# Fetching every step's table rows with GpSimd, in a ring of six, in a graph attention kernel

## What was changed

GpSimd gathers all steps; SyncE only loads the rows of `src_in_block`. The separate sixth place becomes part of the ring, so that step q uses place q % 6. The functions that mapped steps to places, the list of rows for SyncE and its semaphores go away.

```diff
-        RING, LOB = 5, 2
-        PERIOD = 36 * QUADS_PER_CHUNK
-        STEP_ROWS = QUAD * PARTS
-        NSP = -(-NT // CHUNK) * QUADS_PER_CHUNK // PERIOD
-        slot = sb(lists, "gathered", [PARTS, RING + 1, QUAD, SLOT], f32)
-        sync_rows = sb(lists, "rows_for_sync", [NSP, STEP_ROWS], i32)
+        RING, LOB = 6, 2
+        slot = sb(lists, "gathered", [PARTS, RING, QUAD, SLOT], f32)
...
-            e.dma_start(sync_rows[:, :], slist[0:NSP * PERIOD * STEP_ROWS // 1, :].rearrange("(i s) u -> i (s u)", i=NSP)
-                        [:, (PERIOD - 1) * STEP_ROWS:PERIOD * STEP_ROWS]).then_inc(sync_list_loaded, 16)
...
-            e.wait_ge(sync_list_loaded, 16)
-            e.tensor_scalar(sync_rows[:, :], sync_rows[:, :], 8, None, ALU.logical_shift_right).then_inc(sync_rows_made, 1)
...
         def sync_steps(...):
...
-                i = q // PERIOD
-                if i < NSP:
-                    share = CHUNK
-                    r0 = (q % PERIOD // QUADS_PER_CHUNK - 2) * share
-                    if r0 == 0 and i:
-                        e.wait_ge(totalled, i * PERIOD)
-                    for r in range(max(r0, 0), min(r0 + share, STEP_ROWS), CHUNK):
-                        e.load(regs, sync_rows[i:i + 1, r:r + CHUNK])
-                        for m in range(CHUNK):
-                            row = e.snap(regs[m], min_val=0, max_val=N)
-                            p_ = (r + m) % PARTS
-                            e.dma_start(slot[p_:p_ + 1, RING, (r + m) // PARTS, 0:ROW],
-                                        table[bass.ds(row, 1), :]).then_inc(rows_by_sync[i % 4], 16)
...
         def gpsimd_steps(e, first, end, limit):
             for q in range(first, min(end, limit)):
-                if by_sync(q):
-                    continue
-                r = slot_of(q)
-                if pool_no(q) >= RING:
-                    e.wait_ge(totalled, pool_step(pool_no(q) - RING) + 1)
+                r = q % RING
+                if q >= RING:
+                    e.wait_ge(totalled, q - RING + 1)
...
         def vector_steps(...):
...
-                    r = slot_of(q)
+                    r = q % RING
                     e.wait_ge(queried, q + 1)
-                    wait_for_rows(e, q)
+                    e.wait_ge(gathered[q % RING], 16 * QUAD * (q // RING + 1))
```

More of the change, by code:

```diff
@@ L897, in gnn_program @@
         list_turned, list_out_vector, list_out_scalar, low_kept = sem("list_turned"), sem("list_out_vector"), sem("list_out_scalar"), sem("low_kept")
-        list_rows_made, sync_list_loaded, sync_rows_made = sem("list_rows_made"), sem("list_for_sync_loaded"), sem("rows_for_sync_made")
+        list_rows_made = sem("list_rows_made")
         lows_masked, lows_made, lows_stored = sem("lows_masked"), sem("lows_made"), sem("lows_stored")
@@ L982, in gnn_program @@
         gathered = [sem(f"gathered_{i}") for i in range(RING)]
-        rows_by_sync = [sem(f"rows_by_sync_{i}") for i in range(4)]
         lows_loaded = [sem(f"src_in_block_rows_loaded_{i}") for i in range(LOB)]
@@ L994, in gnn_program @@
         leave = {k: sem(f"pass_next_{k}") for k in ENGINES if k != "sync"}
-        pass_sems = [*gathered, *rows_by_sync, *lows_loaded, sums_cleared_vector, sums_cleared_scalar, onehots_made, onehots_T_made, query_summed, queried, added_qk, tanh_made,
+        pass_sems = [*gathered, *lows_loaded, sums_cleared_vector, sums_cleared_scalar, onehots_made, onehots_T_made, query_summed, queried, added_qk, tanh_made,
                      times_phi, scored, weights_made, weighted, totalled, accumulated, row_max, core_max, shift_made, eps_made, *steps_over.values()]
@@ L1001, in gnn_program @@
         TAIL = 5
[L1003 to L1020, removed]
-            if by_sync(q):
-                e.wait_ge(rows_by_sync[q // PERIOD % 4], 16 * STEP_ROWS * (q // PERIOD // 4 + 1))
-            else:
-                e.wait_ge(gathered[pool_no(q) % RING], 16 * QUAD * (pool_no(q) // RING + 1))
         def block_registers(e, name):
@@ L1051, in in_parts, with sync_steps @@
             more(SURE)
[L1053 to L1056, removed]
+        def sync_steps(e, first, end, limit):
             for q in range(first, min(end, limit), QUADS_PER_CHUNK):
@@ L1090, in gpsimd_landed @@
             for r in range(RING):
-                uses = len(range(r, pool_no(end), RING))
+                uses = len(range(r, end, RING))
                 if uses:
@@ L1180, in vector_steps @@
                 if 0 <= q < limit:
-                    r, k = slot_of(q), q % 2
+                    r, k = q % RING, q % 2
                     e.wait_ge(tanh_made, q + 1)
@@ L1408, in _ @@
             rounds, used_tiles = pass_count(e, "sync")
-            regs = block_registers(e, "sync_row")
             with e.Fori(0, rounds):
-                in_parts(e, lambda first, end, limit: sync_steps(e, regs, first, end, limit), used_tiles, None)
+                in_parts(e, lambda first, end, limit: sync_steps(e, first, end, limit), used_tiles, None)
                 over(e, "sync")
```

## The computation

```python
q = (X @ Wq)[src]
k = (X @ Wk)[dst]
e = jnp.tanh(q + k)
scores = e @ Wphi
exp_scores = jnp.exp(scores - jnp.max(scores))
denom = jax.ops.segment_sum(exp_scores, src, num_segments=N)
alpha = exp_scores / (denom[src] + 1e-09)
vy = (X @ Wy_w + Wy_b)[dst]
ve = e @ We
out = jax.ops.segment_sum(alpha[:, None] * (vy + ve), src, num_segments=N)
x = _layernorm(x + out)
```

## The kernel as it stood

| | before |
|---|---|
| median of 3 executions | 5701.3 us (5688.23 to 5705.91) |
| the profiled execution's own time | 5696.79 us |
| its span in the trace | 5695.0 us |
| VectorE busy | 4424.4 us (78%) |
| TensorE busy with matmuls | 3770.7 us (66%) |
| GpSimd busy | 3603.4 us (63%) |
| ScalarE busy | 2757.7 us (48%) |
| indirect gathers of table rows by GpSimd | 3276, from 1316.9 to 5577.8 us |
| rows fetched one by one by SyncE | 2560 |

### Its profile

How to read it: one execution, slowest core, us unless ns; L and a number is a source line. 1 busy time by engine, 2 the same in 40 slices (tenths; PEclk the granted TensorE clock), 3 DMA queues, 4 the chain that set the end, 5 groups by cost and what they waited for, 6 DMA issues and landing times. The chain is left out here.

```text
span 5695.0 us, 88097 instructions
## 1 busy us (share of the span) xinstructions
PE 3770.7 (66%) x19333; PEld 2781.9 (49%) x19333; DVE 4424.4 (78%) x9848; ACT 2757.7 (48%) x10901; POOL 3603.4 (63%) x3540
## 2 busy tenths in 40 slices
PE   7799999994565555655655555555655555555556
PEld 6555555553444444444444444444444444444446
DVE  7688888886777777777777777777777777777777
ACT  3688888883333343333433333333334333333336
POOL 1033333336777777777777777777777777777771
PEclk9866666666667776676677777767677677766677
DMA  2200000003333333333333333333333333333334
GB/s 84 69 5 4 4 4 4 4 4 105 102 103 101 102 102 102 104 103 103 103 104 102 104 99 102 103 103 103 103 103 104 102 98 103 103 102 101 102 94 106
DMA packets 283763, 477.87 MB, mean 84 GB/s; under 512 B 94209, under 2 KB 203363, under 8 KB 282984
## 3 DMA queue, kind: packets, MB, share of 16 engines
q0 software_dynamic: 165184, 324.30, 22.4%
q1 hardware_dynamic: 100262, 142.95, 7.5%
q10 hardware_dynamic: 17794, 4.91, 0.4%
HBM read 456.43 MB, written 20.60 MB: 84 GB/s over the span
## 5 line engine op out<-in xcount | busy, mean ns | idle before, releaser
L1086 POOL DMA_INDIRECT gathered<-table,dst_rows x3276 | 3264.2, 996 | 1017.8 <-issue 971.8
L1120 PE MATMUL bank<-gathered,weighted_onehots 128*128 128x193 f32 x6592 | 1966.3, 465 | 1558.6 <-DVE block_sums L1209 1552.1
L1120 PEld LDWEIGHTS bank<-gathered,weighted_onehots 128*128 128x128 f32 x6592 | 1623.3, 273 | 1769.5 <-issue 1039.8
L1209 DVE TENSOR_TENSOR block_sums<-block_sums,bank 128x193 f32 x3296 | 1166.5, 354 | 524.2 <-issue 119.0
L1131 ACT ACTIVATE gathered<-gathered 128x256 f32<-128x256 f32 x824 | 346.4, 420 | 2267.4 <-DVE gathered L1178 2267.4
L1174 DVE TENSOR_REDUCE gathered<-bank 128x128 f32<-128x384 f32 x1648 | 839.1, 551 | 415.6 <-DMA gathered<-table,dst_rows 405.2
L1142 ACT ACTIVATE weighted_onehots<-src_onehots,edge_weight 128x128 f32<-128x128 bf16 x3296 | 1072.6, 396 | 26.8
L817 ACT ACTIVATE places_past_far<-bank,stat 128x98 bf16<-128x98 f32 x2727 | 884.7, 400 | 130.0 <-DVE place_col L800 90.5
L859 POOL DMA_INDIRECT sorted_list<-sorted_groups,unit_destinations x248 | 318.1, 1283 | 811.4 <-DVE sorted_groups L787 747.5
L1109 PE MATMUL bank<-q_parts,src_onehots_T 128*128 x3296 | 622.4, 323 | 243.5 <-DVE gathered L1178 205.5
L817 ACT ACTIVATION_READ_ACCUMULATOR places_past_far<-bank,stat 128x1 f32 x2727 | 704.5, 265 | 0.0
(11 more groups left out here) (184 smaller groups left out, 2184.4 us busy)
## 6 DMA issues: line engine op xcount, KB each, us to landing
src_in_block_rows<-src_in_block_list SPq DMA_DIRECT2D x206, 512.0 KB
gathered<-table,dst_rows POOLq DMA_INDIRECT x3276
gathered<-table SPq DMA_DIRECT2D x2560, 0.8 KB
table<-in_x SPq DMA_DIRECT2D x4, 1562.5 KB
x_in<-in_x SPq DMA_DIRECT2D x24, 256.0 KB, 3.1
x_again<-in_x SPq DMA_DIRECT2D x48, 128.0 KB, 2.3
out<-out_rows SPq DMA_DIRECT2D x48, 128.0 KB, 1.9
sorted_list<-sorted_groups,unit_destinations POOLq DMA_INDIRECT x248, 2.5
```

Of the source, the lines that this page charges most:

```text
L1086: e.indirect_dma_start(slot[:, r, j, 0:ROW], None, table, bass.IndirectOffsetOnAxis(ap=gidx[:, t:t + 1].bitcast(u32), axis=0)).then_inc(ga ...
L1120: made = e.matmul(SM[q % 2 * 2 + j // 2][:, o:o + SUMS], ohw[:, q % 3, j, :], slot[:, r, j, A:SLOT], start=True, stop=True)
L1209: e.tensor_tensor(sums[:, bass.ds(b, SUMS)], sums[:, bass.ds(b, SUMS)], SM[q % 2 * 2 + j // 2][:, o:o + SUMS], ALU.add).then_inc(accumulat ...
```

## Measured

Change in run time: +0.39%.

| | before | after |
|---|---|---|
| median of 16 executions each | 5701.43 us (5688.23 to 5727.79) | 5723.82 us (5716.1 to 5739.42) |
| ratio to before | | 1.0039, 95% interval 1.0028 to 1.005 |
| the profiled execution's own time (not among the 16) | 5696.79 us | 5713.26 us |
| span of the profiled execution | 5695.0 us | 5711.5 us |
| gathers by GpSimd | 3276 | 3296 |

The kernel is 22.4 us slower. Where it went is read from GpSimd's gathers, which are line 1036 now. This is the view of that line's instructions in the kernel after; it answers to the earlier trace rows. The numbers behind the count are the shortest, median and longest gather in ns, then the starts of the first and the last.

The account below looks back on a forecast made before the run. The prediction took GpSimd's back-to-back gathers to bound the steps: 5701.3 us before plus 26.0 us for 20 more gathers, all other terms nothing, gave 5727.3 us. It predicted 5727 us, 8 times in 10 between 5713 and 5736 us.

Parts of the forecast that it names:

- GpSimd sets the pace: In the steps: GpSimd's 3276 gathers run from 1316.9 to 5577.8 us, one in 1.30 us, and the engines behind have slack.
- 20 gathers at 1.30 us, 26.0 us: In the steps: GpSimd takes back 5 steps, 20 gathers more at 1.30 us each, 26.0 us, all on the path.
- The sixth place gains nothing: In the ring of gathered places: a sixth place gains nothing, since GpSimd didn't wait for places.
- Taking the row fetches away gains nothing: In the steps: dropping SyncE's 2560 row fetches helps only if they slowed the gathers; pace without them the same or slightly slower.
- the late stretch: Behind the first 720 steps, without row fetches: 307 gathers in 400 us, against 309 in two stretches with row fetches.
- The way to the other side: In the steps: row fetches delay gathers unseen; 3296 gathers at 1.29 us take 4252 us, time about 5692 us; no separate chance given.

## Review

### Why the prediction was right

The main cause is that GpSimd's sequence of gathers is the path from 1317 to 5578 us, and the change makes it 20 gathers longer. With the 20 gathers added and all of SyncE's row fetches kept, the kernel took 25.1 us more than before (ratio 1.0042, interval 1.0024 to 1.006); the change took 22.4 us more (1.0039, interval 1.0028 to 1.005), and 27.6 us by the medians of a repeat (1.0046, interval 1.0032 to 1.006).

- **GpSimd sets the pace: right.** A gather takes 946 ns in the median and the next one begins 0.30 us later, before and after; over the timelines of all eight profiled executions, the pause between two gathers is never longer than 0.313 us. Taking 11 more steps off GpSimd made the kernel 54.3 us faster, 1.23 us for each of the 44 gathers, so the other engines had the slack that their waits promised. VectorE was busy for longer in all (4424.4 us against 3603.4 us of GpSimd), but GpSimd's busy time leaves out the 0.30 us between gathers; with it GpSimd has no free time at all from 1317 to 5578 us. A share of busy time would have named the wrong engine.
- **20 gathers at 1.30 us, 26.0 us: right in kind, a shade too large.** 1.30 us was the mean of the train. It holds delays that don't grow with the number of gathers. An undisturbed gather costs 0.946 + 0.305 = 1.251 us, so 20 cost 25.0 us. The gather time beyond 946 ns (the busy time in the lines below less count times 0.946) was 165 us with 3276 gathers, 155 us with 3296 after the change, and 184 us with 3232 when GpSimd had the least to do (there the median gather took 949 ns, which is 10 us of it). It varies by more from profile to profile than the 1 us that was in question, and it is why the two profiled trains differ by 15.1 us and not by 25: 25.0 us for the 20 gathers, less 9.9 us of such delays. The times don't tell 25 from 26 us either: by the interval of the ratio the change costs 16 to 29 us, so it is partly luck that the forecast of 5727 us came within 4 us of the measured 5723.8 us.
- **The sixth place gains nothing: supported, within some us.** No gather waited for a place, with five or with six. Side by side, the changed kernel with a ring of five had the ratio 1.0052 and with six 1.0046, intervals of 0.0014 to 0.0018 either way. An earlier run of the ring of five gave 1.0067 (1.0046 to 1.0088), while the kernel that gathers in a ring of five beside all of SyncE's row fetches had 1.0042 on the same chip. About 20 us of the ring of five's profiled executions were lost ahead of the gathers, at a lower clock of TensorE; the rest of that run isn't explained, and a cost of a few us isn't excluded.
- **Taking the row fetches away gains nothing: supported.** With GpSimd's work unchanged and the 2560 fetches replaced by five DMAs, the ratio was 1.0005, interval 0.9991 to 1.0019. SyncE's fetches cost the path nothing that could be measured (over 5 us is excluded); they were free help of five steps. In the trace of the kernel before they run from 1333 to 4932 us, so the late stretch that the prediction compared was indeed free of them.
- **The way to the other side,** fetches that hide a slower pace, so that all gathers would go at 1.29 us and the kernel end at 5692 us: the profiled train of the change has 4276.0 / 3295 = 1.298 us for 1.301 us before, but with no fetches and 3276 gathers it had 1.305 us. So the small gain is no more than the spread of the executions.

GpSimd's gathers in the page's list of costliest groups, with busy time and mean of one: the kernel before, the changed kernel, and the kernel with 16 steps taken off GpSimd.

```profile
L1086 POOL DMA_INDIRECT gathered<-table,dst_rows x3276 | 3264.2, 996 | 1017.8 <-issue 971.8
L1036 POOL DMA_INDIRECT gathered<-table,dst_rows x3296 | 3273.3, 993 | 1024.3 <-issue 973.7
L1079 POOL DMA_INDIRECT gathered<-table,dst_rows x3232 | 3242.0, 1003 | 1005.5 <-issue 962.8
```

### What to carry to other kernels

When an engine issues DMAs back to back, count its time from start to start, not its busy time: that shows whether it is the limit, and work taken off it was worth about the full period here (1.23 us for a gather), though another engine had the higher busy share. A slow helper engine that takes 5 of 824 steps off the limiting one was worth about 25 us, and its 2560 scattered fetches beside the limiting engine cost nothing that could be measured. For what one instruction more or less is worth, take the period of the undisturbed ones; the mean also holds delays that here come from operations of another engine, made 206 times each whatever the number of gathers.

### What the runs showed of the hardware

**A gather that begins while VectorE builds one-hots ends only after they are done.** The time beyond 946 ns isn't spread evenly. These are two instructions of VectorE and two of GpSimd from the timeline of the kernel after (start, duration in us; the lines between them are left out):

```profile
2009.42 1.22 DVE L1104 TENSOR_TENSOR src_onehots<-src_in_block,row_to_quad 128x2048 bf16<-128x2048 bf16 x1
...
2028.03 1.21 DVE L1104 TENSOR_TENSOR src_onehots<-src_in_block,row_to_quad 128x2048 bf16<-128x2048 bf16 x1
```

```profile
2009.13 0.95 POOL L1036 DMA_INDIRECT gathered<-table,dst_rows  x1 [0.31 <-issue]
...
2028.12 1.95 POOL L1036 DMA_INDIRECT gathered<-table,dst_rows  x1 [0.30 <-issue]
```

The gather that began 0.29 us before the one-hots took 0.95 us. The one that began 0.09 us after them took 1.95 us and ended 0.83 us after they did. So it goes through the whole timeline of this execution: the 150 gathers that began from 0.04 to 1.0 us into this operation all ended 0.81 to 0.84 us after it, while the 10 that began in its first 0.03 us took 0.95 us, as if alone. In the trace of the kernel before, gathers that overlap this operation hold 122 us of the 165 us beyond 946 ns (summed over the timeline), and other gathers that overlap the `src_onehots_T` operation 32 us. Each is made 206 times, however many gathers there are; how many of them hold a gather up depends on where the gathers fall, which is an explanation, not tested, of why the sum varies from execution to execution. The Trainium skill, page "SBUF — State Buffer", section "Who interferes with whom", says that a VectorE instruction with two inputs in SBUF contends with a GpSimd instruction that reads SBUF, and that whichever came first keeps the shared port for its whole length; the held gather agrees with that, since it reads `dst_rows` from SBUF. The other half of the rule isn't seen: the 114 such operations that began while a gather ran took 1.21 to 1.25 us, as long as the others. No run here took the operation away.

**TensorE's clock in the projection differs between executions.** In the two profiled executions of the ring of five it stood at 0.50 (1.2 GHz) from 180 to 240 us, in all others at 0.91 to 1.00 from 180 to 220 us, after the same work: of the 20 us before, TensorE was busy for 15.6 and 15.7 us in the two, and for 15.1 to 16.0 us in the others. These are the matmuls of the node projection from 180 to 240 us, with the mean time of one in ns, in the ring of five and then in the changed kernel:

```profile
L526 PE MATMUL bank<-wk_wq,xT 128*128 128x128 f32 x136 | 32.7, 422 | 0.3 <-ACT xT L480 0.3
```

```profile
L526 PE MATMUL bank<-wk_wq,xT 128*128 128x128 f32 x163 | 21.9, 277 | 0.0
```

422 ns instead of 277 ns, and 20 us on the whole kernel: nearly as much as the change that was measured here. The first gather began at 1337.6 and 1340.8 us in the two executions that had it, and at 1315.1 to 1320.2 us in the six others. What decides it stays open.
